# Attention: projections made transposed and placed by DMAs, in place of TensorE transposes; some exponentials cast by VectorE

## What was changed

The projections of queries and keys are made transposed (weights stationary, all 512 tokens moving), so that heads lie on the partitions at once; rotation and split work on whole 128x512 tiles (`eh`, `el`), and DMAs from the sync engine put the halves into `turned` and `kt`. The 40 transposes of a step of attention a and the 64 of a step of b are gone. The row maxima of two heads are turned together by four small matmuls, copied by ScalarE, and set by a DMA as one row of `tt`; the second scores matmul has 65 rows in place of 128. Values are projected in one piece a step (a) or two (b) in place of four. In b the second exponential of key tiles 1 and 3 is replaced by a copy from `pf` to `ph` on VectorE, and all low halves of b go to GpSimd; in a GpSimd takes key tiles 0 and 1, where it had 1 and 3. The output projection is spread over four tasks. The zeroing of the experts' slots in HBM, two large DMAs at the start before, is cut in pieces of which one goes out with each step.

```diff
 def first_attention():
-    tasks = ["", "V0 TQ01 V1", "TK01 V2", "YT0 V3 m00",
-             "TQ23 m01 m02", "YT1 m03 m10", "WO m11 m12 TX", "m13 LX",
-             "Q0 m20 m21 TT01", "m22 m23 qh0", "m30 XH Q1", "m31",
-             "Q2 m32 qh1 XL", "m33 qh2 Q3", "", "TT23 qh3"]
-    by = {"TK01": "dve", "TQ01": "dve", "TQ23": "act", "TT01": "act", "TT23": "dve"}
-    return Attention("a", True, True, 1, tasks, by, (1, 3))
+    tasks = ["V0 H2", "L2 m00 U0", "m01 Z0 Y0", "m02 m03 K0", "m10 m11 Y1", "m12 m13 K1 W0",
+             "m20 M0 m21 W1", "m22 N0 m23 TX W2 W3", "XK m30 m31 WA P0", "m32 C0 m33",
+             "S0 P1 P2 LX", "C1 H0 C2 M1 P3", "S1 L0 P4 N1 C3 XH", "H1 C4", "L1 S2 XL", ""]
+    return Attention("a", True, True, 1, 5, ["pj", 0, 1, "pj", 0], 1, tasks, ("H2", "L2"), (), (2, 3))
 def second_attention():
-    tasks = ["V0", "TQ01 V1 TK01 V2", "YT0 m00 V3", "TQ23 m01",
-             "YT1 m02 m03", "TK23 m10 WO", "TX m11", "m12 TL01 m13 LX Q0",
-             "m20 TT01", "m21 m22 XH Q1", "", "m23 TL23 m30 m31 XL Q2",
-             "m32", "m33", "Q3", "TT23"]
-    by = {"TQ01": "dve", "TK01": "dve", "TQ23": "dve", "TK23": "dve", "TL01": "act", "TL23": "act",
-          "TT01": "act", "TT23": "dve"}
-    return Attention("b", False, False, GROUP, tasks, by, (1, 2))
+    tasks = ["m00 V0", "m01 U0 m02", "m03 Z0 Y0", "m10 K0 V1 m11", "m12 U1 Y1", "m13 Z1 K1 m20 W0",
+             "M0 m21 m22 W1", "N0 m23 TX m30 W2", "m31 XK m32 W3", "m33 WA P0",
+             "H0 P1", "L0 H1 P2 M1", "L1 H2 P3 N1 LX", "L2 H3 XH", "L3 XL", ""]
+    return Attention("b", False, False, GROUP, 4, ["pj", 0, 1, "pj"], 2, tasks, (), (1, 3), ())
...
-def pe_turn(pe, m, a, s, n, task):
-    tmq, tmk = m.tmq[n.g % 2], m.tmk[n.g % 2]
-    if task[1] == "T":
-        wait(pe, s.max_taken, n.count(HEADS, 8 if task == "TT01" else 16))
-    else:
-        wait(pe, s.heads_low if a.rotary else s.q_free, n.count(4, 4))
-    h0 = int(task[2])
-    for j in range(2):
-        for t in range(NT):
-            if task[1] == "Q":
-                src = tmq[:, t, h0 + j, 0:P]
-            elif task[1] == "T":
-                src = tmq[:, t, h0 + j, HD:HD + P]
-            elif a.kv == 1:
-                src = tmk[:, t, 0, j * P:(j + 1) * P]
-            else:
-                src = tmk[:, t, h0 + j, 0:P] if task[1] == "K" else tmk[:, t, h0 + j, P:2 * P]
-            last = pe.transpose(m.tr16[:, (j * NT + t) * P:(j * NT + t + 1) * P], src, m.ident16[:, :])
-    last.then_inc(s.transposed, 1)
...
+    out = bank(m, where)
+    w = m.w[a.name][:, :, n2.g, i * P:(i + 1) * P]
+    pe.matmul(out, w[:, 0, :], m.xt[:, 0, :], start=True, stop=False)
+    pe.matmul(out, w[:, 0, :], m.xt[:, 1, :], start=False, stop=False)
+    pe.matmul(out, w[:, 1, :], m.xt[:, 0, :], start=False, stop=True).then_inc(s.projected, 1)
...
+def pe_turn_max(pe, m, a, s, st, n, p, main):
+    wait(pe, s.max_taken, n.count(UNITS, UNITS // 2 * (p + 1)))
+    if p == 0 and main and not st.is_first():
+        wait(pe, s.y_kept, st.previous().count(2, 2))
+    elif p == 0:
+        wait(pe, s.max_kept, n.count(2, 0))
+    elif main and st.g == 2 and not st.is_last_batch():
+        wait(pe, s.x_kept, st.b + 2)
+    else:
+        wait(pe, s.max_kept, n.count(2, 1))
+    for t in range(NT):
+        last = pe.matmul(m.tr32[0:MAXES, t * P:(t + 1) * P], m.maxes[:, p, t, :], m.ident16[:, :],
+                         start=True, stop=True)
+    last.then_inc(s.max_turned, 1)
...
+    last = pe.matmul(out, m.kt[par][0:HD + 1, 1, hk, keys], m.tt[par][0:HD + 1, h, q0:T], start=False,
+                     stop=not a.causal, skip_group_check=True)
...
-    act.activation(m.pf[:, r, q0:T], m.st[:, u % 2, q0:T], ACT.Exp, scale=HD ** -0.5)
-    act.activation(m.ph[:, r, q0:T], m.st[:, u % 2, q0:T], ACT.Exp, scale=HD ** -0.5).then_inc(s.exped, 1)
-def act_values_high(act, m, a, s, n, t):
-    wait(act, s.v_projected, n.count(4, t + 1))
-    act.activation(m.vb[n.g % 2][:, t, 0:a.kv, 0:HD], m.pj[:, 0:a.kv * HD].rearrange("p (h d) -> p h d", d=HD),
+    last = act.activation(m.pf[:, r, q0:T], m.st[:, u % 2, q0:T], ACT.Exp, scale=HD ** -0.5)
+    if kc not in a.cast_on_dve:
+        last = act.activation(m.ph[:, r, q0:T], m.st[:, u % 2, q0:T], ACT.Exp, scale=HD ** -0.5)
+    last.then_inc(s.exped, 1)
...
+def act_split_high(act, m, a, s, x, before, i):
+    if before is not None:
+        head = (0, 1, 3)[i] if a.rotary else (1, 1, 3, 3)[i]
+        wait(act, s.max_scored, before.count(UNITS, NT * head + 1))
     if a.rotary:
-        wait(act, s.rope_sum, n.count(4, t + 1))
-        q, k, scale = m.qr[:, t % 2, 0:GROUP, :], m.qr[:, t % 2, GROUP:GROUP + 1, :], 1.0
+        wait(act, s.rope_sum, x.count(3, i + 1))
+        rows = HD if i == 0 else P
+        act.activation(m.eh[0:rows, i, :], m.qr[0:rows, (3 * x.g + i) % 2, :], ACT.Copy).then_inc(s.split_high, 1)
     else:
-        wait(act, s.q_projected, n.count(4, t + 1))
-        heads = m.pj[:, :].rearrange("p (h d) -> p h d", d=HD)
-        q, k, scale = heads[:, 0:GROUP, :], heads[:, GROUP:2 * GROUP, :], 1 / WSCALE
-    act.activation(tmq[:, t, :, HD:P], q, ACT.Copy, scale=scale)
-    act.activation(tmk[:, t, 0:a.kv, 0:P].rearrange("p h (x d) -> p h x d", x=2),
-                   k.unsqueeze(2).to_broadcast([P, a.kv, 2, HD]), ACT.Copy, scale=scale).then_inc(s.heads_high, 1)
+        wait(act, s.projected, x.count(a.projections, i + 1))
+        act.activation(m.eh[:, i, :], bank(m, a.banks[i]), ACT.Copy, scale=1 / WSCALE).then_inc(s.split_high, 1)
+def act_keep_max(act, m, s, n, p):
...
+    act.activation(m.rows[0:2, p, :], m.tr32[0:2, :], ACT.Copy).then_inc(s.max_kept, 1)
...
+def dve_cast(dve, m, a, s, st, u):
     kc = u % NT
     q0 = kc * P if a.causal else 0
     r = u % RING
     wait(dve, s.exped, st.count(UNITS, u + 1))
-    dve.tensor_tensor(m.pl[:, r, q0:T], m.pf[:, r, q0:T], m.ph[:, r, q0:T], ALU.subtract)\
-        .then_inc(s.low_pool if kc in a.pool_tiles else s.low_dve, 1)
+    dve.tensor_copy(m.ph[:, r, q0:T], m.pf[:, r, q0:T]).then_inc(s.cast, 1)
+def low_half(eng, m, a, s, st, u):
+    kc = u % NT
+    q0 = kc * P if a.causal else 0
+    r = u % RING
+    if kc in a.cast_on_dve:
+        wait(eng, s.cast, st.count(a.casts(UNITS - 1), a.casts(u)))
+    else:
+        wait(eng, s.exped, st.count(UNITS, u + 1))
+    eng.tensor_tensor(m.pl[:, r, q0:T], m.pf[:, r, q0:T], m.ph[:, r, q0:T], ALU.subtract)\
+        .then_inc(s.low_dve if kc in a.low_on_dve else s.low_pool, 1)
...
+def dve_rope(dve, m, a, s, x, i):
+    item = (i + 1) // 2
+    r = (3 * x.g + item) % 2
+    wait(dve, s.projected, x.count(a.projections, i + 1))
+    wait(dve, s.rope_sum, x.count(3, item - 1))
+    out = bank(m, a.banks[i])
+    if i == 0:
+        dve.tensor_tensor(m.rope1[0:HD, r, :], out[0:HD, :], m.cos[0:HD, :], ALU.mult)
+        dve.tensor_tensor(m.rope2[0:HD, r, :], out[HD:P, :], m.sin[HD:P, :], ALU.mult).then_inc(s.p_free, 1)
+    elif i % 2:
+        dve.tensor_tensor(m.rope1[:, r, :], out, m.cos[:, :], ALU.mult).then_inc(s.p_free, 1)
+    else:
+        dve.tensor_tensor(m.rope2[:, r, :], out, m.sin[:, :], ALU.mult).then_inc(s.p_free, 1)
+def dve_split_low(dve, m, a, s, x, i):
+    wait(dve, s.split_high, x.count(a.splits, i + 1))
+    dve.scalar_tensor_tensor(out=m.el[:, i, :], in0=bank(m, a.banks[i]), scalar=1 / WSCALE, in1=m.eh[:, i, :],
+                             op0=ALU.mult, op1=ALU.subtract).then_inc(s.p_free, 1)
...
+    dve.tensor_reduce(m.maxes[:, h // 2, qt, h % 2:h % 2 + 1], m.mx[:, k % 2, 0:(qt + 1) * P if a.causal else T],
...
+def pool_rope_sum(pool, m, a, s, x, i):
+    wait(pool, s.p_free, x.count(a.projections, 2 * i + 1))
+    wait(pool, s.split_low, x.count(3, i - 1))
+    r = (3 * x.g + i) % 2
+    rows = HD if i == 0 else P
+    pool.tensor_tensor(m.qr[0:rows, r, :], m.rope1[0:rows, r, :], m.rope2[0:rows, r, :], ALU.add)\
+        .then_inc(s.rope_sum, 1)
+def pool_split_low(pool, m, a, s, x, i):
+    wait(pool, s.split_high, x.count(3, i + 1))
+    rows = HD if i == 0 else P
+    pool.tensor_tensor(m.el[0:rows, i, :], m.qr[0:rows, (3 * x.g + i) % 2, :], m.eh[0:rows, i, :], ALU.subtract)\
+        .then_inc(s.split_low, 1)
...
+def sp_place_queries(sp, m, s, x, p, i):
+    par = x.g % 2
+    for j in range(2):
+        h, half = 2 * p + j, slice(j * HD, (j + 1) * HD)
+        sp.dma_start(m.turned[0:HD, :, par, h, :], m.eh[half, i:i + 1, :].to_broadcast([HD, 2, T]))\
+          .then_inc(s.placed[h], 16)
+        sp.dma_start(m.qt[par][HD:P, h, :], m.el[half, i, :]).then_inc(s.placed[h], 16)
+def sp_place_keys(sp, m, a, s, x, p, i):
+    par = x.g % 2
+    for j in range(1 if a.kv == 1 else 2):
+        hk = (x.g // 2) % 2 if a.kv == 1 else 2 * p + j
+        placed = s.keys_placed if a.kv == 1 else s.placed[2 * p + j]
+        half = slice(j * HD, (j + 1) * HD)
+        sp.dma_start(m.kt[par][0:HD, 0, hk, :], m.eh[half, i, :]).then_inc(placed, 16)
```

(185 more changed lines are left out.)

317 lines of the change are left out of this document (125 added, 192 removed).

## What the kernel has to compute

```python
x = x + attn_a(layernorm(x))
x = x + experts(layernorm(x))
x = x + attn_b(layernorm(x))
x = x + experts(layernorm(x))
# attn: softmax(q @ k.T / sqrt(64), masked in a) @ v, heads side by side, @ Wo; a rotates q and k first
```

## Where the time went without the edit

| | before |
|---|---|
| time, median of 3 runs | 2503.87 us (2503.22 to 2504.39) |
| the profiled execution: span | 2507.9 us |
| TensorE, busy | 1893.8 us, 76% of the span |
| TensorE weight loads, busy | 1398.8 us, 56% |
| VectorE, busy | 1904.9 us, 76% |
| ScalarE, busy | 1606.5 us, 64% |
| GpSimd, busy | 1049.2 us, 42% |
| DMA packets, bytes | 141784, 99.45 MB |

### One profiled run, no edit

The page is one execution under the profiler, slowest core; times in us unless marked ns, Lnnn a source line. Parts: engine busy times, 40 slices in busy tenths (PEclk is TensorE's granted clock), DMA queues, the critical chain, the costliest instruction groups (busy, mean ns, idle before and its releaser), DMA issues.

```text
span 2507.9 us, 70738 instructions
## 1 busy us (share of the span) xinstructions
PE 1893.8 (76%) x23616; PEld 1398.8 (56%) x23617; DVE 1904.9 (76%) x4703; ACT 1606.5 (64%) x3653; POOL 1049.2 (42%) x1219
## 2 busy tenths in 40 slices
PE   1786878887787871397389898989898989961694
PEld 0565656666665661376156666666666666641573
DVE  4875786778777767576788787878787878867676
ACT  2664665667666660376188787878787878850573
POOL 2554455446445436565033232323232323336463
PEclk9998999999999995699699999999999999985897
DMA  9999100000000002222100000000000000003224
GB/s 252 158 158 160 22 3 3 2 3 2 3 2 3 2 2 91 75 80 74 53 2 2 3 2 3 2 3 2 3 2 3 2 2 2 2 26 97 70 80 134
DMA packets 141784, 99.45 MB, mean 40 GB/s; under 512 B 7665, under 2 KB 134897, under 8 KB 141041
## 3 DMA queue, kind: packets, MB, share of 16 engines
q1 hardware_dynamic: 132208, 75.89, 17.2%
q0 software_dynamic: 9216, 18.96, 2.3%
HBM read 29.47 MB, written 56.97 MB: 34 GB/s over the span
## 4 chain that ended last, share of the span: by engine, by line
PE 33%; DVE 26%; issue 18%; POOL 11%; ACT 7%; DMA 3%; DVEq 1%; SPq 0%; POOLq 0%; ACTq 0%
DVE tmq L610 7%; PE pj L333 5%; POOL qr L689 4%; PE tr L233 4%; DVE pl L555 4%; PE mx L262 3%; PE tr L324 2%; PE pv L1049 2%; POOL slots_in L986 2%; ACT tmk L448 2%; POOL tmq L693 2%; DVE turned L644 2%; PE st L284 2%; PE st L285 2%; ACT ph L428 2%
## 5 line engine op out<-in xcount | busy, mean ns | idle before, releaser
L555 POOL TENSOR_TENSOR pl<-pf,ph 128x512 f16<-128x512 f32 (+2 forms) x512 | 495.5, 972 | 1047.1 <-ACT ph L428 1047.1
L427 ACT ACTIVATE pf<-st 128x512 f32<-128x512 f32 (+3 forms) x1024 | 542.9, 530 | 217.7 <-PE st L285 104.6
L610 DVE TENSOR_REDUCE tmq<-mx 128x1 f16<-128x512 f32 (+3 forms) x1024 | 567.9, 585 | 27.7 <-PE mx L265 24.2
L428 ACT ACTIVATE ph<-st 128x512 f16<-128x512 f32 (+3 forms) x1024 | 546.7, 534 | 0.0
L310 PE MATMUL pv<-vb,ph 128*128 128x66 f16 x3328 | 414.6, 194 | 52.9 <-DVE pl L555 26.9
L313 PE MATMUL pv<-vb,ph 128*128 128x64 f16 x3328 | 414.8, 195 | 0.0
L315 PE MATMUL pv<-vb,pl 128*128 128x66 f16 x3328 | 411.7, 193 | 2.0 <-issue 2.0
L310 PEld LDWEIGHTS pv<-vb,ph 128*128 128x128 f16 x3328 | 316.6, 98 | 163.4 <-issue 38.2
L284 PE MATMUL st<-turned,kt 128*128 128x512 f16 (+3 forms) x1024 | 354.6, 346 | 57.1 <-issue 45.6
L262 PE MATMUL mx<-kt,turned 128*128 128x512 f16 (+3 forms) x1024 | 332.9, 343 | 64.9 <-DVE tmq L610 61.6
L555 DVE TENSOR_TENSOR pl<-pf,ph 128x512 f16<-128x512 f32 (+1 forms) x512 | 364.6, 712 | 10.3 <-ACT ph L428 10.0
(11 more groups left out here) (188 smaller groups left out, 4612.8 us busy)
## 6 DMA issues: line engine op xcount, KB each, us to landing
slots_in<-xb SPq DMA_DIRECT2D x2, 17544.0 KB, 183.6
xb<-slots_in SPq DMA_DIRECT2D x80, 129.0 KB
kt<-xn SPq DMA_DIRECT2D x32, 256.0 KB
yt<-returned SPq DMA_DIRECT2D x32, 256.0 KB, 4.3
returned<-y,to POOLq DMA_INDIRECT x160
yt<-in_w_dram SPq DMA_DIRECT2D x1, 2048.0 KB, 13.6
kt<-in_w_dram SPq DMA_DIRECT2D x1, 2048.0 KB, 18.1
slots_in<-kt,slot POOLq DMA_INDIRECT x128, 2.4
```

What stands on the lines that cost most here:

```text
L427: act.activation(m.pf[:, r, q0:T], m.st[:, u % 2, q0:T], ACT.Exp, scale=HD ** -0.5)
L428: act.activation(m.ph[:, r, q0:T], m.st[:, u % 2, q0:T], ACT.Exp, scale=HD ** -0.5).then_inc(s.exped, 1)
L555: dve.tensor_tensor(m.pl[:, r, q0:T], m.pf[:, r, q0:T], m.ph[:, r, q0:T], ALU.subtract)\
L610: dve.tensor_reduce(m.tmq[n.g % 2][:, qt, h, P:P + 1], m.mx[:, k % 2, 0:(qt + 1) * P if a.causal else T], AX.X, ALU.max).then_inc(s.max_ta ...
```

## Expected

The prediction took TensorE to bound attention b and waits between engines to bound attention a. From 2504 us it took 155 for b and 65 for a, rounded to 2285 us, expected between 2190 and 2400.

## On the chip

Slower: a run takes 6.1% more time than it did.

The kernel after takes 2657.77 us (median of 4 runs, 2656.5 to 2660.56), beside 2504.13 us before: a ratio of 1.0607, 95% interval 1.0592 to 1.0622. It is 6% slower. Of the ten executions of the kernel with four edits together, described further down, one took 7551.56 us, and the ratio given there is that of the other nine.

The account below looks back on a forecast made before the run.

Parts of the forecast that it names:

- In b TensorE was to set the pace: Attention b: TensorE, busy 90%, bounds the step; its work falls from 27.7 to about 23.3 us a step.
- the old density of 90%: Attention b: TensorE stays busy 90% of the step as before, so a step would take 25.9 us.
- the sum: Whole kernel: 2504 less 155 for attention b and 65 for attention a, rounded to 2285 us; experts unchanged.
- The work of the transposes: Attention b: transposes cost 5.0 us a step and go; eight small matmuls at 78 ns come back, 0.6 us.
- the 4.9 of the forecast: Attention b: a step falls from 30.8 to 25.9 us; 32 steps save about 155 us.
- The engines' loads: Attention b: ScalarE loses 8 of 32 exponentials, VectorE its low halves; both lose evacuations; GpSimd rises to 19.3 us a step.
- the cast, put at 0.5 us by estimate: Attention b: VectorE gains 8 casts, which no profile row prices, put at 0.5 us.
- Attention a was to gain 2 us a step: Attention a: a step was counted 2 us shorter, 65 us in all.
- Waits between engines bound this phase: Attention a: no engine is full, TensorE 78% busy, so waits set the step and only 2 us a step count.
- The gain in work: Attention a: all 40 transposes cost 3.3 us a step; projecting rotated copies beside plain ones gives back about half.
- The way in which it would end slower: DMAs late for the next step's first maxima, or GpSimd's low halves holding the mix: 2580 us; slower had chance 0.08.

Follow-up runs that it names:

- four edits together: Kernel after with b's first maxes two units later, b's DMAs head by head, a's first max one unit later, a's low half of x on GpSimd: 2498.44 us.

## Looking back

### Why the prediction was wrong

The main cause of the measured outcome: the DMAs that took the place of the transposes land too late. In attention b their queue first stands 1.9 us at a DMA ahead of them, then issues them one after the other at 0.65 us each, and the last takes 2.0 us to land; TensorE comes to the next step's first max scores before that. In a they are issued as soon as GpSimd has ended the low half that they carry, and the max starts 2.8 us after it. TensorE halts 3.2 us a step in attention b and 2.2 us in a, and in the traces its clock is at 0.50 for some us around a halt. With the maxes of b alone moved two units later, the same work in another order, the kernel took 2555.68 us in place of 2657.77; with this, an earlier first head, a later first max in a and one subtraction moved to GpSimd it took 2498.44 us, as before (ratio 0.9994).

Point by point:

- In b TensorE was to set the pace, fall from 27.7 to 23.3 us of work a step, and at the old density of 90% end a step in 25.9 us; the sum gave the arrival of the DMAs no time. This step failed. Over 24 steps TensorE worked 28.1 us a step before and 27.6 after, and was idle 3.1 and 5.4: before, the max scores waited for VectorE, 1.1 us a step, and after for the DMAs, 3.1 us in the same 24 steps. TensorE was 84% busy, at a clock of 0.89, and the step went from 31.16 to 33.00 us.
- The work of the transposes was also mis-sized. The 5.0 us a step were the busy time of their groups, in which each short burst carries the tail of its last matmul. If of each matmul only the time counts that the ones before it had not filled, the transposes fill 3.8 us of a step, and the small matmuls that came back 0.7. In the chain of the kernel before, in order of time, eight transposes mostly take 0.45 to 0.50 or 0.62 us, 56 to 78 ns each:

```profile
1498.85 0.62 PE tr L233 x8
1502.40 0.45 PE tr L233 x8
```

- With the four edits named above b's step was 29.08 us, 2.1 us under that of before and not the 4.9 of the forecast. The density was then 89%, close to the 90% reckoned with; TensorE's work was 25.7 us, a fall of 2.4 us where 4.4 were counted on. So with the halt gone it is the size of the saved work that was missed.
- The engines' loads were foreseen: ScalarE and VectorE fell far, and the cast, put at 0.5 us by estimate, measured 0.49. Undoing the casts and the moved low halves alone left the time at 2663.11 us: this part was beside the point while the halt was there.
- Attention a was to gain 2 us a step. It lost 2.7, of which 1.9 are waits and 0.8 longer work of TensorE. "Waits between engines bound this phase" was right, and then a gain was counted without asking which waits the change would set up. The gain in work was small as well: counted as above, the transposes filled 2.9 us a step, but the wider projections took 1.6 us more, and the turning of the maxima, which the sum for a leaves out, 0.7. With the first max one unit later the kernel took 2618.16 us and a's step fell by 1.3 us; with two units the wait for the DMAs was all but gone, but one for ScalarE's exponentials had grown, and it took 2641.49 us. The rest of a's loss, about half of it, is open: ScalarE waits for GpSimd's rotation sums (2.1 us a step, how much of it on the path is not known), which was not tried, and the wait for the banks of the projections is only 0.2 us a step longer than before.
- The way in which it would end slower was named, "the DMAs, some 20 a step on one queue with a fixed latency, arrived late for the first maxima of the next step", with a chance of 0.08 for a slower kernel, at 31 us a step in b and 30 in a. That is what happened, and in b it cost more, 33.0 us. It deserved a place in the sum: 7 issues and a landing were to be set against the units between the split, in units 11 and 12, and the first max, in unit 0 of the next step.

The Trainium skill bears on this step: its page "DMA: Bandwidth & Descriptors", section "Issuing engines are not separate DMA queues", says that issuing on several engines only saves the sequencer's time, "which is usually small relative to the DMA itself". For one DMA the trace shows 0.6 us to issue beside 2.0 to land; for a queue of them it does not agree, as seven issues in a row are 4.5 us, more than twice the landing.

### What to carry to other kernels

When DMAs take the place of work on an engine, count the issues that stand ahead of the first consumer, times the issue time, plus one landing, plus what the queue waits for ahead of them, and set that against the time between the producer and the consumer in program order. If it doesn't fit, move the consumer later or order the DMAs by first need before anything else: here these edits took back the 6%. A density measured before does not carry over to a kernel with other waits.

### What the runs showed of the hardware

In attention b TensorE's clock was found at the lower of its levels around each halt: 0.50 from 1666 to 1668 us, for one, after 2.99 us in which TensorE waited for the DMAs, where 1.00 was granted before the halt and again 4 us after it. Matmuls of 512 columns took 0.43 us there and 0.22 us later. In each of 24 steps of b the lower level was granted once, 167.3 us in all, beside 30.7 us in the kernel before and 37.5 with the four edits together; the same 7152 matmuls kept TensorE busy 661.47 us with the halts and 617.85 with those edits. So a halt cost more than its own length.

VectorE can be shut out for long. In a, its subtraction of two tensors in SBUF, 0.69 us beside an idle GpSimd (at 1027.11 us) and 1.11 us at this place in the kernel before, took 5.37 us, in the timeline:

```profile
252.93 5.37 DVE L499 TENSOR_TENSOR xn<-xn 128x512 f16<-128x512 f32 x1
```

GpSimd ran six instructions without a gap, the last five of them in that time:

```profile
250.81 1.39 POOL L655 TENSOR_TENSOR rope<-rope 128x512 f32<-128x512 f32 x1 [2.13 <-DVE rope L567]
252.15 1.27 POOL L662 TENSOR_TENSOR el<-rope,eh 64x512 f16<-64x512 f32 x1
253.38 2.02 POOL L537 TENSOR_TENSOR pl<-pf,ph 128x512 f16<-128x512 f32 x2
255.37 1.15 POOL L662 TENSOR_TENSOR el<-rope,eh 128x512 f16<-128x512 f32 x1
256.49 1.25 POOL L655 TENSOR_TENSOR rope<-rope 128x512 f32<-128x512 f32 x1
```

VectorE ends at 258.30, 0.56 us after the last of them. In b, where GpSimd ran two low halves in a row (to 1662.23 us), the same subtraction took 1.45 us and ended 0.55 us after them. The Trainium skill's page "SBUF — State Buffer", section "Who interferes with whom", says that a VectorE instruction with two SBUF inputs contends with a GpSimd instruction that reads SBUF, and that the one that came second is blocked fully until the first is done. The trace agrees that it is a block and not a slowing, but in a it lasted over the five GpSimd instructions that followed one another, not over one. It cost no time that could be measured: with the subtraction on GpSimd the ratio to the kernel before stayed 1.0607.
